# One-hot columns of two embedding tables: one 512-wide VectorE instruction, or two of 256

## The chip, the cores and the metric

The kernel runs on one core of a Trainium2 chip. The metric is the device time of one execution, in microseconds (us). Three runs of the kernel before took 456.76, 458.08 and 462.0 us; the median is 458.08 us.

## The reference, cut to what matters

```python
# ids: (2048, 32) int32; tbl_f: (rows_f, 128) float32, rows_f is 1000, 1250, 12500 or 125000
e = jnp.stack([tbl_f[ids[:, f]] for f in range(32)], axis=1)      # (2048, 32, 128)
dot = jnp.einsum('bnd,bmd->bnm', e, e)                            # all pairs of the 32 vectors
z = dot[:, iu, ju]                                                # upper triangle, 496 numbers a row
h = jnp.concatenate([z, dense_ctx], axis=1)                       # 496 + 16 = 512
h = jnp.maximum(h @ W_top1 + b_top1, 0.0)                         # 512 -> 512
h = jnp.maximum(h @ W_top2 + b_top2, 0.0)                         # 512 -> 256
y = h @ W_top3                                                    # 256 -> 1
```

## The kernel before, in words

The batch of 2048 rows is cut into 8 blocks of 256 rows (`BLOCKS`, `BS`), each of two halves of 128. Every row needs 32 embedding vectors, and these come in two ways.

**Gathered tables.** 20 of the 32 features are fetched from device memory by indirect DMAs that the POOL queue issues (line 269): one instruction per feature and half, so 40 a block and 320 in all. They go in groups of four into five slots; POOL waits on `turned` before it fills a slot again, TensorE transposes each group (line 539) once its four transfers have landed, and ScalarE moves the result to `embT` (line 403).

**Looked-up tables.** The 12 others are small: nine of 1000 rows and three of 1250 rows. They are loaded once into SBUF. Each is cut into chunks of 125 table rows, so 8 or 10 chunks, and each is split into a high and a low part whose sum is the full value: ScalarE rounds (`round_high`, line 395), VectorE subtracts (`split_low`, line 305). A lookup is a matmul with a one-hot matrix: for chunk `c`, column `b` of the one-hot holds a 1 in the partition whose table row batch row `b` wants. The tables are taken in six pairs (`LOOKUPS`). VectorE makes the one-hots (`make_onehots`, lines 319 to 329) by comparing `row_sb`, where each batch row's index stands less the first row of the partition (`shift_rows`, line 310), with the constant `c`. One instruction does both tables of the pair, 2 x 256 columns; in the one pair whose tables have 8 and 10 chunks, the last two chunks are for one table alone and are 256 wide. A block thus has 52 such instructions, 50 of 512 and 2 of 256 columns.

The one-hots lie in a ring of 13 places (`RING`), each wide enough for both tables. They are handed over in units of up to four chunks: `onehot_ready` is raised once a unit, by its last instruction, and TensorE gives a unit's places back with `onehot_used` after its matmuls (line 526: two 256-column matmuls, high and low, for each chunk of each table). VectorE waits for that before it writes a place again.

**After the lookup** TensorE forms the pair products of each batch row (line 555), VectorE and ScalarE move half of them each to `dots_sb` (lines 335 and 419), DMAs spread them to device memory and read them back as the diagonals that the first layer wants (`pairs`), and the three layers follow (lines 565, 572 and 580). The order of all of this is written out by hand for each engine. VectorE's order in the first block is: split two tables, one-hots of one pair, split two more, and so on for six pairs. Later it is: one-hots of the rest of this block, shift, one-hots of the first three pairs of the next block, with the moves of the dots between them. The tables' loads take turns in three buffers, so the load of table `j` waits for `low_done` of table `j - 3`.

Of the kernel before, what the change touches and what calls it, by code (L numbers as in the profile page):

```python
# [9 lines left out]
ALU = mybir.AluOpType  # L10
# [17 lines left out]
RP = 125  # L28
CHUNKS = tuple(n // RP for n in LOOKED_ROWS)
# [13 lines left out]
RING = 13  # L43
# [41 lines left out]
def units_before(place):  # L85

    k, p = divmod(place - RING, PLACE_AT[ALL_UNITS])
    return ALL_UNITS * k + sum(at <= p for at in PLACE_AT[:-1])
# [14 lines left out]
def build(nc, ids, lookup_ids, lookup_counts, row_counts, first_rows, tables, dense, eye, w1, b1, w2, b2, w3, out):  # L103
    with ExitStack() as ctx:
        def sb(name, shape, dt=F32):
            return ctx.enter_context(nc.sbuf_tensor(name, shape, dt))
# [12 lines left out]
        row_sb = sb("row_sb", [P, NL, BS], F16)  # L119
        first_rows_sb = sb("first_rows_sb", [P, len(ALIKE)])  # L120
        onehot = sb("onehot", [P, RING, 2, BS], F32R)
# [154 lines left out]
        def _(dve):  # L276
# [42 lines left out]
            def make_onehots(k, i, units=slice(None)):  # L319

                for u, chunks in list(enumerate(UNITS[i]))[units]:
                    at = PLACE_AT[ALL_UNITS] * k + PLACE_AT[UNIT_AT[i] + u]
                    if at + len(chunks) > RING:
                        dve.wait_ge(onehot_used, units_before(at + len(chunks) - 1))
                    for slot, c in enumerate(chunks):
                        j0, j1 = (2 * i, 2 * i + 2) if c < CHUNKS[2 * i] else (2 * i + 1, 2 * i + 2)
                        inst = nc.vector.tensor_scalar(onehot[0:RP, (at + slot) % RING, j0 - 2 * i:2, :],  # L327
                                                       row_sb[0:RP, j0:j1, :], float(c), None, ALU.is_equal)
                    inst.then_inc(onehot_ready, 1)

            def move_dots(k, h):
# [15 lines left out]
            split_low(1)  # L347
            dve.wait_ge(rows_shifted, 1)
            make_onehots(0, 0)
            split_low(2)  # L350
            split_low(3)
            dve.wait_ge(row_loaded, DMA)
            shift([(n, max(j0, HEAD), j1) for n, (j0, j1) in enumerate(ALIKE)]).then_inc(rows_shifted, 1)
            make_onehots(0, 1)
            dve.wait_ge(rows_shifted, 2)
            for i in range(2, LOOKUPS):
                split_low(2 * i)
                split_low(2 * i + 1)
                make_onehots(0, i)
# [382 lines left out]
```

## Time and profile before

| | |
|---|---|
| median of three runs | 458.08 us |
| profiled execution, its own time | 457.94 us |
| its span, first to last instruction | 456.1 us |
| TensorE (PE) busy | 394.8 us, 87% |
| POOL busy | 325.5 us, 71% |
| VectorE (DVE) busy | 187.9 us, 41% |
| ScalarE (ACT) busy | 124.9 us, 27% |
| mean granted TensorE clock | 0.984 of full speed |

The span is 1.84 us shorter than the execution's own time; that part lies outside the first and last instruction. Busy time is the time inside instructions only, so an engine that issues one instruction after another with a pause between them looks idle in the pauses. Whether an engine bounds the kernel is seen from what it waits for, not from its share.

### The profile page before, as it was taken

How to read it: one execution, taken by the hardware profiler on the slowest of the kernel's cores; microseconds unless marked ns; L12 is line 12 of the kernel's file. 1: busy time of each engine (PE TensorE's matmuls, PEld its weight loads, DVE VectorE, ACT ScalarE, POOL GpSimd, SP SyncE). 2: the span in 40 equal slices, each digit the busy share in tenths (PEclk: the TensorE clock that was granted, in tenths of full speed). 3: DMA queues.
4: the chain of work that ended last, by engine and by line, in shares of the span. 5: the costliest groups of instructions: out<-in, count | busy, mean ns of one | idle time of the engine just before them, and what ended most of it. 6: DMA issues, size and time to landing. Idle time of an engine off the chain costs nothing.

```text
span 456.1 us, 14884 instructions
## 1 busy us (share of the span) xinstructions
PE 394.8 (87%) x6544; PEld 360.5 (79%) x6544; DVE 187.9 (41%) x479; ACT 124.9 (27%) x259; POOL 325.5 (71%) x324
## 2 busy tenths in 40 slices
PE   0387799999799989999799979999899988999566
PEld 0387688988799879888699869998799877987455
DVE  3699473743064432753064431553145432520000
ACT  2244322222122331323222321232222322223212
POOL 4788777777777777777777777777777777777300
PEclk9999999999899999999999998999999999999799
DMA  7888631733136131633136131452327231342330
GB/s 197 217 220 222 243 108 50 145 119 98 53 101 167 46 98 52 143 116 98 52 94 170 47 98 52 111 148 57 93 60 173 80 98 52 103 89 65 90 73 6
DMA packets 53415, 49.05 MB, mean 108 GB/s; under 512 B 42796, under 2 KB 43116, under 8 KB 53256
## 3 DMA queue, kind: packets, MB, share of 16 engines
q1 hardware_dynamic: 25720, 24.48, 19.7%
q0 software_dynamic: 10240, 20.99, 17.5%
q10 hardware_dynamic: 17424, 3.17, 3.9%
q8 instruction: 19, 0.31, 0.3%
q14 instruction: 12, 0.10, 0.1%
HBM read 40.15 MB, written 8.58 MB: 107 GB/s over the span
## 4 chain that ended last, share of the span: by engine, by line
POOL 55%; issue 18%; PE 12%; DMA 7%; DVE 4%; ACT 1%; ACTq 1%; POOLq 0%; SPq 0%
POOL gathered L269 55%; PE looked L526 5%; DMA place<-tbl 4%; PE dots L555 3%; DVE low L305 2%; DVE onehot L327 1%; PE trans L539 1%; PE hidden L565 1%; DMA first_rows_sb<-first_rows 1%; DMA gathered<-tbl,rows_all 1%; ACT high L395 1%; DMA counts_sb<-row_counts 1%; ACTq L206 1%; DMA pairs<-spread 1%; PE hidden L572 0%
## 5 line engine op out<-in xcount | busy, mean ns | idle before, releaser
L269 POOL DMA_INDIRECT gathered<-tbl,rows_all x320 | 325.3, 1016 | 101.8 <-issue 96.0
L526 PE MATMUL looked<-onehot,high 125*128 125x256 f32 x816 | 208.1, 294 | 24.4 <-DVE onehot L327 24.1
L526 PE MATMUL looked<-onehot,low 125*128 125x256 f32 x816 | 201.6, 286 | 0.0
L526 PEld LDWEIGHTS looked<-onehot,high 125*128 125x128 f32 x816 | 158.7, 194 | 27.2 <-DMA eye_sb<-eye 18.7
L526 PEld LDWEIGHTS looked<-onehot,low 125*128 125x128 f32 x816 | 159.0, 195 | 0.0
L327 DVE TENSOR_SCALAR onehot<-row_sb 125x512 fp32r<-125x512 f16 (+1 forms) x416 | 149.4, 429 | 15.6 <-PE looked L526 15.4
L539 PE MATMUL trans<-eye_sb,gathered 128*128 128x128 f32 x320 | 51.4, 284 | 26.0 <-DMA gathered<-tbl,rows_all 20.1
L403 ACT COPY embT<-trans 128x512 f32<-128x512 f32 x80 | 47.1, 589 | 88.8 <-PE trans L539 62.0
L411 ACT COPY embT<-looked 128x256 f32<-128x256 f32 x96 | 33.3, 398 | 129.3 <-PE looked L526 124.3
L539 PEld LDWEIGHTS trans<-eye_sb,gathered 128*128 128x128 f32 x320 | 36.2, 144 | 34.6 <-issue 25.1
L565 PE MATMUL hidden<-pairs,place 128*128 128x256 f32 (+1 forms) x288 | 61.6, 360 | 1.7 <-DMA pairs<-spread 1.5
L555 PEld LDWEIGHTS dots<-embT 128*32 128x32 f32 x4096 | 45.8, 112 | 18.5 <-issue 11.5
L555 PE MATMUL dots<-embT 128*32 128x32 f32 x4096 | 54.4, 202 | 3.9 <-issue 2.8
L565 PEld LDWEIGHTS hidden<-pairs,place 128*128 128x128 f32 x288 | 47.7, 190 | 6.7 <-DMA pairs<-spread 1.7
L335 DVE COPY dots_sb<-dots 128x512 f32<-128x512 f32 x16 | 11.1, 692 | 97.0 <-PE dots L555 97.0
L340 DVE COPY y_sb<-hidden 128x2 f32<-128x2 f32 (+1 forms) x9 | 1.4, 159 | 105.1 <-PE hidden L580 105.1
L572 PE MATMUL hidden<-place 128*128 128x256 f32 (+1 forms) x144 | 30.7, 358 | 0.9 <-ACT place L425 0.9
L425 ACT ACTIVATE place<-hidden,b_sb 128x256 f32<-128x256 f32 (+1 forms) x36 | 16.1, 450 | 48.8 <-PE hidden L565 48.8
L572 PEld LDWEIGHTS hidden<-place 128*128 128x128 f32 x144 | 23.9, 190 | 3.5 <-ACT place L425 1.3
L310 DVE TENSOR_SCALAR row_sb<-row_sb,first_rows_sb 128x768 f16<-128x768 f16 (+3 forms) x17 | 9.9, 623 | 37.6 <-DMA row_sb<-lookup_rows 37.6
L395 ACT CAST high<-place 125x1024 fp32r<-125x1024 f32 (+1 forms) x12 | 13.1, 1102 | 22.7 <-DMA place<-tbl 18.8
L305 DVE TENSOR_TENSOR low<-place,high 125x1024 fp32r<-125x1024 f32 (+1 forms) x12 | 15.3, 1284 | 6.9 <-DMA first_rows_sb<-first_rows 4.0
(15 smaller groups left out, 39.1 us busy)
## 6 DMA issues: line engine op xcount, KB each, us to landing
spread<-dots_sb SPq DMA_DIRECT2D x62, 128.0 KB
row_sb<-lookup_rows SPq DMA_DIRECT2D x7, 768.0 KB
gathered<-tbl,rows_all POOLq DMA_INDIRECT x320
place<-tbl SPq DMA_DIRECT2D x9, 448.0 KB
pairs<-spread SPq DMA_DIRECT2D x56, 32.0 KB
pairs<-spread ACTq DMA_DIRECT2D x56, 32.0 KB
place<-tbl SPq DMA_DIRECT2D x3, 560.0 KB
place<-w SPq DMA_DIRECT2D x1, 1024.0 KB
```

The costliest lines, as they stand in the source:

```text
L269: nc.gpsimd.indirect_dma_start(out=gathered[:, n % SLOTS, j, :], out_offset=None, in_=tables[f], in_offset=bass.IndirectOffsetOnAxis(ap=ro ...
L305: nc.vector.tensor_tensor(low[0:RP, part], raw[:, j % RAW, 0:CHUNKS[j] * P], high[0:RP, part].bitcast(F32), ALU.subtract).then_inc(low_don ...
L327: inst = nc.vector.tensor_scalar(onehot[0:RP, (at + slot) % RING, j0 - 2 * i:2, :], row_sb[0:RP, j0:j1, :], float(c), None, ALU.is_equal)
L395: nc.scalar.copy(high[0:RP, CHUNK_AT[j] * P:CHUNK_AT[j + 1] * P], raw[:, j % RAW, 0:CHUNKS[j] * P]).then_inc(high_done, 1)
L403: nc.scalar.copy(embT[:, HALVES[h], GROUP * g:GROUP * (g + 1)], trans[:].rearrange("p f b -> p b f")).then_inc(trans_free, 1)
L411: inst = nc.scalar.copy(embT[:, HALVES[h], NG + 2 * i:NG + 2 * i + 2], looked[i % BANKS][:, :, HALVES[h]].rearrange("p f b -> p b f"))
L425: nc.scalar.activation(dst[:, c, cols], hidden[u % 2][:, cols], ACT.Relu, bias=bias[:, c:c + 1]).then_inc(relu_done, 1)
L526: inst = nc.tensor.matmul(looked[i % BANKS][:, j - 2 * i, :], part[0:RP, cols], onehot[0:RP, place, j - 2 * i, :], start=(c == 0 and j == ...
L539: inst = nc.tensor.transpose(trans[:, j, :], gathered[:, n % SLOTS, j, :], eye_sb[:])
L555: inst = nc.tensor.matmul(dots[32 * s:32 * s + 32, t, :], e, e, start=True, stop=True)
L565: inst = nc.tensor.matmul(hidden[c % 2][:, cols], w1_sb[:, r, c * P:(c + 1) * P], pairs[:, r, cols], start=(r == 0), stop=(r == PLANES - 1))
L572: inst = nc.tensor.matmul(hidden[c % 2][:, cols], w2_sb[:, r, c * P:(c + 1) * P], h1T[:, r, cols], start=(r == 0), stop=(r == C1 - 1))
```

## The change

For each chunk the kernel before issues one comparison over both tables of the pair. The changed kernel loops over the two tables and issues one comparison of 256 columns for each table that has the chunk. Values, places in the ring, units, semaphores and every other engine's program stay as they were; the last instruction of a unit still raises `onehot_ready`.

```diff
                     for slot, c in enumerate(chunks):
-                        j0, j1 = (2 * i, 2 * i + 2) if c < CHUNKS[2 * i] else (2 * i + 1, 2 * i + 2)
-                        inst = nc.vector.tensor_scalar(onehot[0:RP, (at + slot) % RING, j0 - 2 * i:2, :],
-                                                       row_sb[0:RP, j0:j1, :], float(c), None, ALU.is_equal)
+                        for j in (2 * i, 2 * i + 1):
+                            if c < CHUNKS[j]:
+                                inst = nc.vector.tensor_scalar(onehot[0:RP, (at + slot) % RING, j - 2 * i, :],
+                                                               row_sb[0:RP, j, :], float(c), None, ALU.is_equal)
                     inst.then_inc(onehot_ready, 1)
```

## Rows read from the trace of the kernel before

**Rows 1.** The page, part 4: the chain that ended last.

```profile
POOL 55%; issue 18%; PE 12%; DMA 7%; DVE 4%; ACT 1%; ACTq 1%; POOLq 0%; SPq 0%
```

**Rows 2.** All waits: engine and line, what it waited for, total us, times, longest.

```profile
POOL gathered L269 <- issue: 96.0, 315, 0.3
...
PE looked L526 <- DVE onehot L327: 24.1, 6, 18.8
PE trans L539 <- DMA gathered<-tbl,rows_all: 20.1, 11, 3.2
...
POOL gathered L269 <- PE trans L539: 1.2, 4, 0.3
```

**Rows 3.** Line 269 alone: count, ns min/median/max, first and last start.

```profile
L269 POOL DMA_INDIRECT gathered<-tbl,rows_all x320: 940/945/2196, 5.0 to 426.6; - x160
```

**Rows 4.** POOL in order of time, 50 to 60 us: start, duration, instruction, idle before.

```profile
51.98 0.94 POOL L269 DMA_INDIRECT gathered<-tbl,rows_all  x1 [0.30 <-issue]
...
58.22 0.94 POOL L269 DMA_INDIRECT gathered<-tbl,rows_all  x1 [0.30 <-issue]
```

**Rows 5.** POOL in order of time, 63 to 68 us.

```profile
63.58 1.09 POOL L269 DMA_INDIRECT gathered<-tbl,rows_all  x1 [0.30 <-issue]
...
67.76 1.08 POOL L269 DMA_INDIRECT gathered<-tbl,rows_all  x1 [0.30 <-issue]
```

**Rows 6.** VectorE in order of time; equal instructions in a row are merged (x16).

```profile
62.34 5.68 DVE L327 TENSOR_SCALAR onehot<-row_sb 125x512 fp32r<-125x512 f16 x16
```

**Rows 7.** VectorE in the head of the kernel, a split of a table.

```profile
31.79 1.21 DVE L305 TENSOR_TENSOR low<-place,high 125x1024 fp32r<-125x1024 f32 x1
```

**Rows 8.** POOL in the head: one of the nine gathers that meet a split, and the last.

```profile
31.92 1.90 POOL L269 DMA_INDIRECT gathered<-tbl,rows_all  x1 [0.30 <-issue]
...
46.69 2.20 POOL L269 DMA_INDIRECT gathered<-tbl,rows_all  x1 [0.30 <-issue]
```

**Rows 9.** POOL: the second of seven gathers that meet a shift.

```profile
95.14 1.35 POOL L269 DMA_INDIRECT gathered<-tbl,rows_all  x1 [0.30 <-issue]
```

**Rows 10.** Single 512-column one-hots of one run; the second row is three after the first.

```profile
151.41 0.41 DVE L327 TENSOR_SCALAR onehot<-row_sb 125x512 fp32r<-125x512 f16 x1
...
152.41 0.47 DVE L327 TENSOR_SCALAR onehot<-row_sb 125x512 fp32r<-125x512 f16 x1
```

**Rows 11.** The last 256-column one-hot of the first block, and what follows it at once.

```profile
43.88 0.28 DVE L327 TENSOR_SCALAR onehot<-row_sb 125x256 fp32r<-125x256 f16 x1
44.08 1.48 DVE L305 TENSOR_TENSOR low<-place,high 125x1280 fp32r<-125x1280 f32 x1
```

**Rows 12.** VectorE by line and shape: count, busy us, mean ns.

```profile
L327 DVE TENSOR_SCALAR onehot<-row_sb 125x512 fp32r<-125x512 f16 x400 | 145.0, 433 | 15.6 <-PE looked L526 15.4
...
L327 DVE TENSOR_SCALAR onehot<-row_sb 125x256 fp32r<-125x256 f16 x16 | 5.0, 353 | 0.0
```

**Rows 13.** Line 269 in stretches of 40 gathers: stretch, its length, POOL busy, count.

```profile
4.00:63.50 59.50, 46.35 (x40) 1.00 0.77 208
...
168.30:220.20 51.90, 39.74 (x40) 1.00 0.38 96
...
sum 424.00, POOL 325.25; mean POOL 40.66
```

**Rows 14.** TensorE and VectorE around the one-hots that are wanted soonest.

```profile
183.87 5.03 DVE L327 TENSOR_SCALAR onehot<-row_sb 125x512 fp32r<-125x512 f16 x14
...
185.67 0.28 PE L526 MATMUL looked<-onehot,low 125*128 125x256 f32 x1
```

**Rows 15.** The last gather, and the transposes behind it.

```profile
426.58 0.94 POOL L269 DMA_INDIRECT gathered<-tbl,rows_all  x1 [0.30 <-issue]
...
429.09 1.11 PE L539 MATMUL trans<-eye_sb,gathered 128*128 128x128 f32 x4 [0.75 <-DMA gathered<-tbl,rows_all]
```

**Rows 16.** The first transpose, and the first gather that reuses its slot.

```profile
29.47 0.60 PE L539 MATMUL trans<-eye_sb,gathered 128*128 128x128 f32 x4
...
34.12 1.80 POOL L269 DMA_INDIRECT gathered<-tbl,rows_all  x1 [0.30 <-issue]
```

## The prediction

> **What bounds the kernel now.** I read the chain of waits first, since busy shares mislead here: TensorE is busy 87% of the span and POOL only 71%, yet the chain that ended last runs through POOL for 55% and through "issue" for 18% [rows 1]. The list of waits says what that issue time is. Of the 320 gathers 315 have only a fixed pause of 0.30 us before them, 96.0 us in all, and POOL waited for TensorE 1.2 us in total [rows 2]. From 5.0 us to the last gather at 426.6 us [rows 3] it issues without a stop. TensorE in turn stood still 20.1 us for gathered rows [rows 2]: it is nearly as long as POOL, but it waits for it. After the last gather come its landing, the last transposes and the last block's layers, which hang on it [rows 15]. So the end moves by what the 320 gathers gain or lose, as long as TensorE keeps up.
>
> What VectorE does matters through this: **its instructions lengthen the gathers.** With VectorE idle, five gathers step from 51.98 to 58.22 us, 1.248 us each, 0.94 of it the gather [rows 4]. During a run of one-hots three step from 63.58 to 67.76 us, 1.393 each, every gather 1.09 [rows 5, 6]. The pause is 0.30 both times. What happens is plainest at a table split: one runs from 31.79 to 33.00 us [rows 7]; the gather that started at 31.92 ended at 33.82 [rows 8], 0.82 after the split's end, where a free gather takes 0.94. So a gather reaches, 0.12 us after its start, a point at which it waits until VectorE's present instruction is over, and then needs 0.82.
>
> The same explains the even 1.09. After one such point the next is 0.82 + 0.30 + 0.12 = 1.248 us later (to rounding). One-hots of 512 columns follow each other at (152.41 - 151.41) / 3 = 0.333 us [rows 10], and each gather also holds VectorE up a little: 1.393 - 4 x 0.333 = 0.06 us. The fourth border between instructions thus comes at 1.393, the third at 1.06 was missed, and the gather waits 0.145 us. The two engines are locked, four one-hots to a gather.
>
> The Trainium skill, SBUF — State Buffer, § Who interferes with whom, has it as a rule: a `tensor_scalar` in a two-port mode and GpSimd take a shared pair of ports exclusively, for a whole instruction. By that rule the trace agrees (1.09 against 0.94 us); it also infers that two-input instructions do not hold back descriptor making, and there the gather of 1.90 us [rows 8] decides the other way.
>
> **How much of it there is.** Gathers sum to 325.25 us [rows 13]; at the median 0.945 [rows 3] they would be 302.4, so 22.9 us are waits. Nine gathers meet splits in the head and take 0.13 to 1.25 us extra (the last of them the most, 2.20 in all [rows 8]), 6.4 together; seven meet shifts, as the one of 1.35 us [rows 9], some 2.0 together. The other 14.5 us belong to one-hots. Cross-check: 400 x 0.333 + 16 x 0.20 = 136.4 us of one-hots, a gather every 1.333 us of them, is 102 gathers x 0.145 = 14.8.
>
> **The change, part by part.**
>
> *VectorE's own time.* A 256-column one-hot exists: it lasts 0.28 us and the next instruction starts 0.20 us after it [rows 11]. A pair costs 0.40 in place of 0.333, and 400 of them [rows 12] cost 26.7 us more, 3.4 a block. VectorE is busy 187.9 of 456.1 us, so after the head this lies in its idle time. Nearest need: at 183.87 us VectorE starts a run whose first unit of four TensorE wants when it has done the unit before, at 185.67 + 0.12 [rows 14]. Now it is ready at 183.87 + 3 x 0.333 + 0.06 + 0.42, about 185.35; after, at 183.87 + 7 x 0.20 + 0.06 + 0.28 = 185.6, plus some 0.15 to be seen. That is about even; I take 0.1 us, seven times, 0.7 us on TensorE (0 to 2). Within a pair of tables TensorE needs 16 matmuls x 0.12 = 1.92 us a unit and VectorE 1.66, so the supply keeps up.
>
> *The head.* Splits and one-hots follow each other on VectorE there, with short gaps. 50 pairs x 0.067 = 3.4 us, of which the gaps may take some: TensorE's first block is 0 to 3.4 us later; I take 2.5, as VectorE is seldom idle there. POOL does not feel it: the first slot that it reuses was free at 30.07, and it came at 34.12 us [rows 16], 4 us later.
>
> *Does TensorE keep up?* Its 20.1 us of waits for gathers are the reserve. 2.5 + 0.7 us of lateness and the 8.5 us by which gathers come earlier (next) leave 8.4. Cost on the path: 0 (if that cover were gone, lateness would count one for one).
>
> *The gathers.* Borders now come every 0.20 us. After a gather's point the sixth lies at 6 x 0.20 + 0.06 = 1.26 us, and the next point is at 1.248: the wait falls from 0.145 to 0.012. In between, the first gather that meets a run finds VectorE anywhere in an instruction and waits half of one, 0.10. The trace has no long narrow run, so bounds: below, no wait at all, 0; above, the seventh border, 1.46 - 1.248 = 0.212 a gather. I take 0.012, since every number in it is a row, and keep both. 816 x 0.20 = 163.2 us of one-hots, one gather each 1.20 us of them, is 136 gathers. There are about 50 runs (41 to 60, by how small a gap parts them): 50 x 0.10 + 86 x 0.012 = 6.0 us. In place of 14.5 that is **8.5 us less**. Splits and shifts keep their 8.4 us, give or take 2, as gathers meet them at other moments.
>
> *Nothing else* is issued more or less: no DMA, semaphore or matmul moves, and the queues of SP and ACT see a unit's flag at most 0.3 us later, behind waits that end elsewhere. The tail has no one-hots.
>
> **Sum**: 457.94 (the profiled execution, 0.14 under the median) - 8.5 = **449.4 us**. Its own bounds are 446 (no entry waits, luck with the splits) and 453.
>
> **The rivals.**
>
> *The sixth border is missed.* It is reached with 12 ns to spare. If the pitch in long narrow runs is under 0.198, or VectorE's hold-up under 0.048 us, it comes too early and the gather waits for the seventh. Then a gather per 1.40 us of one-hots, 117 of them: 50 x 0.10 + 67 x 0.212 = 19.2 us, 4.7 more than now: 462.6 us, and 464 with TensorE's lateness shown. For: the margin is thin, and the 0.20 rests on eight places. Against: those round to 0.20 each, and any delay of VectorE only moves a border later. Chance 0.18.
>
> *No lock.* Waits are scattered, half an instruction each: 136 x 0.10 = 13.6 us, 0.9 less than now: 457.0. For: shorter steps slip more easily. Against: the wide ones keep step within 0.01 us [rows 5]. Chance 0.22.
>
> *VectorE becomes the bound.* All 26.7 us land on the end: 484.6. For: TensorE waits 24.1 us for one-hots [rows 2]. Against: 18.8 of these are one wait, the start, and all six are in the head. With the rest of TensorE's lateness together 0.05. The rule that speaks for it is in the Trainium skill, VectorE: DVE Perf Modes, § The TRN2 errata: SBUF latency is exposed once per instruction, so make tiles of at least 512 elements. The trace agrees on the price (0.40 against 0.333); its table, 58 cycles and half the columns, would give 0.39 against 0.33, an estimate from that page.
>
> *The narrow form runs in a slower mode.* The rows at 0.28 us against 0.41 exclude it: 256 columns fewer save 0.13 us, at 0.52 ns each.
>
> **How the numbers follow.** Forecast 0.55, no lock 0.22, missed border 0.18, VectorE or TensorE late 0.05. The range takes 446 from the forecast's low end and reaches over the second case to the missed border's 463; what is left out is about 0.15. Faster by over 1% (below 453.5; 1% is about what a measurement of this kernel tells from no change): the forecast but for its tail, 0.55. Within 1%: no lock and half of the missed border, 0.28. Slower: the other half and late VectorE, 0.17.
>
> **What would show it.** Line 327: 816 instructions, 0.28 us each, 0.20 apart, 0.26 where a gather holds one up. Gathers inside runs at 0.94 to 0.96, stepping 1.26; 1.15 to 1.16 would be the missed border, a spread between 0.94 and 1.14 no lock. Line 269 in total near 317 us. POOL still waits for nothing but issue; TensorE's waits for gathers fall to 8 to 12 us. I am wrong if the gathers' total doesn't move, or if it moves and the end does not.

## The result, and the profile after

The changed kernel takes 453.88 us, the median of six runs, against 458.13 us before: a ratio of 0.9886 with a 95% interval of 0.9846 to 0.9926 (the two medians alone give 0.9907). Runs of a second series, on a chip where both kernels were slower, gave 0.9899 (0.9858 to 0.9939). So it is about 1% faster: 4.2 us where 8.5 were forecast, inside the stated range. The runs that lay visibly apart from the others are left out of the ratios; the only profile of head_only, below, is of such a run.

The page of the changed kernel, its busy times and its two groups of interest; lines after 327 have moved down by one.

```profile
PE 403.2 (89%) x6544; PEld 369.5 (82%) x6544; DVE 224.3 (50%) x879; ACT 125.2 (28%) x259; POOL 318.1 (70%) x324
...
L269 POOL DMA_INDIRECT gathered<-tbl,rows_all x320 | 317.9, 993 | 101.7 <-issue 96.0
...
L328 DVE TENSOR_SCALAR onehot<-row_sb 125x256 fp32r<-125x256 f16 x816 | 185.6, 302 | 5.0 <-PE looked L527 4.7
```

VectorE works 36 us longer, the 320 gathers 7.4 us shorter (325.3 before). The waits:

```profile
POOL gathered L269 <- issue: 96.0, 315, 0.3
...
PE looked L527 <- DVE onehot L328: 22.6, 5, 18.0
...
PE trans L540 <- DMA gathered<-tbl,rows_all: 9.9, 6, 2.9
...
POOL gathered L269 <- PE trans L540: 1.2, 4, 0.3
```

POOL still never stops, as in [rows 2]. TensorE's waits for gathers have halved, 20.1 to 9.9 us: the rows come earlier, and TensorE itself is busy 8.4 us longer (403.2 against 394.8 us; a second profile of the kernel before has 400.0, so part of this differs from execution to execution). It waits no longer for one-hots than before (22.6 against 24.1 us), so no cost of VectorE's 36 us is seen on the path. The chain that ended last, in this profile and in a second one of the changed kernel:

```profile
PE 38%; POOL 27%; issue 10%; DVE 9%; DMA 8%; ACTq 3%; SPq 2%; ACT 1%
```

```profile
POOL 53%; issue 18%; PE 15%; DMA 6%; DVE 6%; ACT 1%; ACTq 1%; POOLq 0%; SPq 0%
```

In the kernel before POOL has 55% of it [rows 1]. Here it is TensorE once and POOL once: the two are now about equally long, and POOL is no longer the bound alone.

What a gather meets inside a run of one-hots, POOL in order of time, and VectorE at the same time (single rows of a run of equal instructions):

```profile
180.60 1.03 POOL L269 DMA_INDIRECT gathered<-tbl,rows_all  x1 [0.30 <-issue]
181.94 1.02 POOL L269 DMA_INDIRECT gathered<-tbl,rows_all  x1 [0.31 <-issue]
183.26 1.03 POOL L269 DMA_INDIRECT gathered<-tbl,rows_all  x1 [0.30 <-issue]
```

```profile
181.34 0.41 DVE L328 TENSOR_SCALAR onehot<-row_sb 125x256 fp32r<-125x256 f16 x1
...
181.67 0.48 DVE L328 TENSOR_SCALAR onehot<-row_sb 125x256 fp32r<-125x256 f16 x2
181.86 0.28 DVE L328 TENSOR_SCALAR onehot<-row_sb 125x256 fp32r<-125x256 f16 x1
182.06 0.28 DVE L328 TENSOR_SCALAR onehot<-row_sb 125x256 fp32r<-125x256 f16 x1
182.26 0.28 DVE L328 TENSOR_SCALAR onehot<-row_sb 125x256 fp32r<-125x256 f16 x1
182.47 0.28 DVE L328 TENSOR_SCALAR onehot<-row_sb 125x256 fp32r<-125x256 f16 x1
182.67 0.40 DVE L328 TENSOR_SCALAR onehot<-row_sb 125x256 fp32r<-125x256 f16 x1
182.99 0.27 DVE L328 TENSOR_SCALAR onehot<-row_sb 125x256 fp32r<-125x256 f16 x1
```

Gathers step 1.33 us and take 1.02 to 1.03, between the 1.09 of before [rows 5] and the 0.95 of the forecast. 123 of the 320 have that length. The one-hots are 0.20 us apart, as forecast, but once per gather one lasts 0.41 and the next starts 0.33 later (181.34 to 181.67): VectorE is held up 0.13 us, not 0.06. Six steps and the hold-up are 6 x 0.20 + 0.13 = 1.33 us, which is the sixth border; the wait is 0.08. The one-hots thus make the gathers wait 10.3 us in all, where the kernel before has 14.5: 4.2 us less. The other 3.2 of the 7.4 us come from splits and shifts met at other moments.

Then the end. The last gather starts at 419.1 us (426.6 in [rows 3]), 7.5 earlier, the last four transposes at 421.67 (429.09 in [rows 15]). But behind them come 30.5 us, where the kernel before has 27.0. TensorE in the tail of the changed kernel, the two bursts of layer 1, and the granted clock (the number after the counts) of stretches there:

```profile
428.75 5.45 PE L566 MATMUL hidden<-pairs,place 128*128 128x128 f32 x32 [0.36 <-DMA pairs<-spread]
...
440.01 6.58 PE L566 MATMUL hidden<-pairs,place 128*128 128x128 f32 x32 [0.30 <-issue]
```

```profile
418.00:425.00 7.00, 5.08 (x129) 0.54 0.26 51
429.00:432.50 3.50, 3.50 (x19) 0.55 0.54 155
432.50:439.00 6.50, 3.93 (x34) 1.00 0.27 41
439.00:445.50 6.50, 6.20 (x30) 0.50 0.00 0
```

In the kernel before the same bursts took 4.3 us (from 436.60 to 440.90, with a gap) and 3.84:

```profile
436.60 2.05 PE L565 MATMUL hidden<-pairs,place 128*128 128x128 f32 x16 [0.80 <-DMA pairs<-spread]
438.85 2.05 PE L565 MATMUL hidden<-pairs,place 128*128 128x128 f32 x16 [0.20 <-ACT place L425]
...
446.67 3.84 PE L565 MATMUL hidden<-pairs,place 128*128 128x128 f32 x32 [0.69 <-DMA pairs<-spread]
```

TensorE had stood idle for 2.9 us ahead of 419.19 us, and at about 418.5 its clock went from 2.4 to 1.2 GHz and came and went from there on. So two things stand between the 8.5 us of the forecast and the 3.9 us by which the two profiled executions differ: the last gather gained 1.0 us less, and the tail lost 3.5. The experiments ask whether the lock is what moves the gathers, what sets the hold-up, and whether the tail belongs to the change.

### The profile page after: what moved, and what is told of

Its sections match the earlier page's. It is cut to its first block, busy times and chain, and to the rows that moved or that the text cites. A ratio compares the mean times of both kernels' runs of the same rounds, so it can differ in the third digit from the quotient of the medians.

```text
span 452.2 us, 15284 instructions
## 1 busy us (share of the span) xinstructions
PE 403.2 (89%) x6544; PEld 369.5 (82%) x6544; DVE 224.3 (50%) x879; ACT 125.2 (28%) x259; POOL 318.1 (70%) x324
## 4 chain that ended last, share of the span: by engine, by line
PE 38%; POOL 27%; issue 10%; DVE 9%; DMA 8%; ACTq 3%; SPq 2%; ACT 1%
POOL gathered L269 27%; PE looked L527 18%; PE hidden L566 7%; PE dots L556 6%; DVE onehot L328 5%; PE trans L540 4%; ACTq L206 3%; DVE low L305 2%; DMA row_sb<-lookup_rows 2%; PE hidden L573 2%; DMA spread<-dots_sb 2%; SPq L206 2%; PE hidden L581 1%; DMA lookup_rows<-lookup_row 1%; DMA gathered<-tbl,rows_all 1%
## 5 line engine op out<-in xcount | busy, mean ns | idle before, releaser
L269 POOL DMA_INDIRECT gathered<-tbl,rows_all x320 | 317.9, 993 | 101.7 <-issue 96.0
L527 PE MATMUL looked<-onehot,high 125*128 125x256 f32 x816 | 210.9, 296 | 23.3 <-DVE onehot L328 22.6
L328 DVE TENSOR_SCALAR onehot<-row_sb 125x256 fp32r<-125x256 f16 x816 | 185.6, 302 | 5.0 <-PE looked L527 4.7
L527 PEld LDWEIGHTS looked<-onehot,high 125*128 125x128 f32 x816 | 160.4, 197 | 26.3 <-issue 24.5
L566 PE MATMUL hidden<-pairs,place 128*128 128x256 f32 (+1 forms) x288 | 65.7, 381 | 0.7 <-DMA pairs<-spread 0.4
L556 PE MATMUL dots<-embT 128*32 128x32 f32 x4096 | 55.7, 201 | 4.5 <-issue 3.4
L566 PEld LDWEIGHTS hidden<-pairs,place 128*128 128x128 f32 x288 | 52.0, 211 | 5.5 <-DMA pairs<-spread 0.5
L540 PEld LDWEIGHTS trans<-eye_sb,gathered 128*128 128x128 f32 x320 | 36.9, 145 | 22.1 <-issue 14.5
```

The lines of the kernel that those rows point to most:

```text
L269: nc.gpsimd.indirect_dma_start(out=gathered[:, n % SLOTS, j, :], out_offset=None, in_=tables[f], in_offset=bass.IndirectOffsetOnAxis(ap=ro ...
L527: inst = nc.tensor.matmul(looked[i % BANKS][:, j - 2 * i, :], part[0:RP, cols], onehot[0:RP, place, j - 2 * i, :], start=(c == 0 and j == ...
L540: inst = nc.tensor.transpose(trans[:, j, :], gathered[:, n % SLOTS, j, :], eye_sb[:])
L556: inst = nc.tensor.matmul(dots[32 * s:32 * s + 32, t, :], e, e, start=True, stop=True)
L566: inst = nc.tensor.matmul(hidden[c % 2][:, cols], w1_sb[:, r, c * P:(c + 1) * P], pairs[:, r, cols], start=(r == 0), stop=(r == PLANES - 1))
```

## The experiments

The theory at the start (the lock): a gather waits for the border between two of VectorE's one-hots, which are made two columns at a time (0.52 ns a column [rows 10, 11]), and the borders count from its last waiting point, plus a hold-up. Rivals: waits scattered at random; the gain coming from other moments of meeting the splits; the tail slower because the last gather is earlier.

### The changed kernel and the kernel before, once more

> The changed kernel as it is, again, for a narrower interval. Lock theory (a gather waits for the border between two VectorE instructions): the last gather starts 7 us earlier than before, as in its first profile, and the end moves by that less what TensorE's clock costs behind the last gather: ratio 0.985 to 0.990, 451 to 454 us. If the second profile shows the tail behind the last transpose at 27 us again (27.0 before, 30.4 in the first profile of the changed kernel), the lower granted clock there belongs to the single execution; if it is again 29 us or more, it belongs to the changed timing.

Measured: 455.51 us against 460.86 of the kernel before beside it, ratio 0.9899 (0.9858 to 0.9939). Last gather at 419.9 us, gathers 317.3 us in all; behind the last four transposes (422.85 us) 30.2 us of a span of 453.1. By the mark set above this spoke for the changed timing; the next run takes that back.

> The kernel before, profiled a second time. Clock theory: the 27.0 us behind its last transpose in the first profile were a favourable execution, in which both bursts of 32 layer-1 matmuls ran at the full granted clock (4.3 and 3.8 us); all profiles of other variants show 5.2 to 6.6 us each at times of half clock, whatever the one-hots. Then this one shows 29 to 31 us there, too. Rival, that an earlier last gather makes the tail slower: 27 us again. The gathers repeat: last one starts at 426 to 428 us, 325 us in total.

Measured: 459.77 us, ratio to the same kernel beside it 0.9987 (0.9946 to 1.0027). Its last gather started at 424.4 us, not 426 to 428, and the gathers took 323.1 us, not 325, so a profile of the same kernel moves this point by 2 us. Its tail, TensorE in order of time:

```profile
426.96 1.11 PE L539 MATMUL trans<-eye_sb,gathered 128*128 128x128 f32 x4 [0.51 <-DMA gathered<-tbl,rows_all]
...
434.46 5.47 PE L565 MATMUL hidden<-pairs,place 128*128 128x128 f32 x32 [0.77 <-DMA pairs<-spread]
...
445.44 5.44 PE L565 MATMUL hidden<-pairs,place 128*128 128x128 f32 x32 [0.30 <-DMA pairs<-spread]
```

The tail is 456.5 - 426.96 = 29.5 us, both bursts 5.4 to 5.5. Of the 3.5 us by which the first two profiles differ here, 2.5 are found between two executions of the kernel before. Averages of two profiles each: last gather 425.5 and 419.5 us, so 6.0 us earlier; tail 28.3 and 30.4. The theory's 29 to 31 us came, and the rival's 27 did not; but 30.4 against 28.3 leaves open whether some of the tail belongs to the change.

### Which blocks bring the gain

The new loop is used in some blocks and the old instruction in the others; the first kernel has `k > 0` here, the second `k == 0`.

```diff
                     for slot, c in enumerate(chunks):
+                        if k > 0:
+                            for j in (2 * i, 2 * i + 1):
...
+                        else:
+                            j0, j1 = (2 * i, 2 * i + 2) if c < CHUNKS[2 * i] else (2 * i + 1, 2 * i + 2)
...
```

> 256-wide one-hots in all blocks but the first, the old 512-wide ones in the first. Lock theory: gathers inside runs of one-hots take 1.02 in place of 1.09 us from block 1 on, 4 to 4.5 us off the gathers' total, the head as before: 453.5 to 455 us. Rival, that the gain comes from the head (splits met at other moments): 457 to 459 us.

Measured: ratio 0.9947 (0.9908 to 0.9987), 457.6 against 460.86 us. Last gather at 421.7 us; gathers inside runs 1.02 and 1.03 (99 of them); 320.4 us in all. The 453.5 to 455 us were meant for the chip of the first runs, 0.990 to 0.993 of the kernel before; the rival's 457 to 459 are 0.998 and more. The ratio lies between the two.

> 256-wide one-hots in the first block only. Lock theory: in the head the gathers gain 1 us from shorter waits inside one-hots and -1 to +3 us from meeting the splits at other moments; 3 us were gained there in the changed kernel's profile, so the last gather starts 1 to 3 us earlier and the time is 455 to 458 us. Rival, that the whole gain comes from the head: 453 to 454 us.

Measured: ratio 0.9964 (0.9922 to 1.0006), 459.5 us; last gather at 425.1 us, 322.5 us in all, inside runs still 1.08 to 1.09. The steady blocks bring 3.8 us of the last gather's 6.0, against the average of before; the head's 0.4 is inside the 2 us between two profiles, and its ratio does not part from 1. That the whole gain is the head's is refuted.

The gathers show more than the last start does. What each takes over 0.945 us, summed by the VectorE instruction that runs 0.12 us after its start, in us (shifts and the rest make 1.2 to 2.0 more):

| profile | one-hots, first 60 us | one-hots, behind | splits |
|---|---|---|---|
| before | 1.7 | 12.8 | 6.4 |
| before_again | 1.8 | 12.9 | 4.1 |
| steady_only | 1.9 | 8.6 | 5.5 |
| head_only | 1.3 | 13.0 | 3.9 |
| changed | 1.4 | 8.8 | 4.0 |
| after_again | 1.3 | 9.1 | 3.0 |

The one-hots' part repeats within 0.3 us and falls only where the new loop is: by about 4 us in the steady blocks and 0.4 us in the head. The splits' part differs by 2.3 us between two profiles of the kernel before. It is lower with the new loop in the head, but the sets nearly touch (4.1 and 4.0) and overlap once filled_after, below, is taken in (5.0), so how much of it belongs to the change stays open.

### What sets the hold-up: the width of the one-hots

In three kernels the one-hots from block 1 on cover only the first 224, 192 or 160 of their 256 columns, so their steps are shorter; the other columns keep what an earlier use left there. These have one profile and one run each. Shortened, against the changed kernel:

```diff
-  tensor_scalar(onehot[0:RP, place, j - 2 * i, :],     row_sb[0:RP, j, :],     float(c), None, ALU.is_equal)
+  tensor_scalar(onehot[0:RP, place, j - 2 * i, 0:224], row_sb[0:RP, j, 0:224], float(c), None, ALU.is_equal)
```

> From block 1 on each 256-wide one-hot covers only its first 224 columns (the others keep old values), so they follow each other 0.183 us apart in place of 0.2015. Lock theory with the hold-up of 0.12 us that the changed kernel shows: the sixth border after a gather's point lies at 6 x 0.183 + 0.12 = 1.22 us, before the next point at 1.248, so the gather waits for the seventh, 1.40: gathers inside runs 1.09 to 1.10 us, LONGER than the 1.02 of the full width, though VectorE works less; gathers in total 322 to 325 us, 456 to 458 us. Rival, waits scattered over half an instruction, or in proportion to VectorE's busy time: shorter than 1.02 us, total under 318 us, 451 to 453 us.

Measured: 0.97 to 0.98 us, 311.6 us in all, one run of 452.75 us. The fixed hold-up is refuted. The rival's three numbers all came; what speaks against scattered waits is that they are even (103 of the 276 gathers after the head have 0.97 or 0.98). POOL and VectorE of this kernel, single rows:

```profile
187.84 0.97 POOL L269 DMA_INDIRECT gathered<-tbl,rows_all  x1 [0.31 <-issue]
189.12 0.97 POOL L269 DMA_INDIRECT gathered<-tbl,rows_all  x1 [0.30 <-issue]
```

```profile
187.73 0.26 DVE L334 TENSOR_SCALAR onehot<-row_sb 125x224 fp32r<-125x224 f16 x1
187.92 0.26 DVE L334 TENSOR_SCALAR onehot<-row_sb 125x224 fp32r<-125x224 f16 x1
...
188.48 0.43 DVE L334 TENSOR_SCALAR onehot<-row_sb 125x224 fp32r<-125x224 f16 x1
188.83 0.26 DVE L334 TENSOR_SCALAR onehot<-row_sb 125x224 fp32r<-125x224 f16 x1
```

The steps are 0.185 us, but the held one costs 0.175 more (188.48 to 188.83). Put on a common clock, with 0 at the moment at which the gather goes on (0.82 us before its end), the one-hot behind the held one starts at 0.99 us with 512 columns, at 0.86 with 256, at 0.84 with 224, and in the two kernels that follow at 0.82 with 192 and 0.81 with 160; nearly every gather inside a run has these numbers within 0.01 us (62 to 115 in each). Take off what the held one's own columns need at 0.52 ns each (0.27, 0.13, 0.12, 0.10, 0.08 us), and 0.72 us is left all five times. So the gather does not add a fixed time: it holds VectorE off until a fixed moment, and the one-hot held there then makes all its columns. Borders count from there, which I call the window. The two expectations that follow and the mixed version's write its end as 0.92 to 0.94 us after the waiting point. That is right for 256 columns only: it has their wait of 0.08 us in it, which the narrower ones do not have.

> From block 1 on each 256-wide one-hot covers only its first 192 columns (the others keep old values), 0.167 us apart. Window theory: VectorE is held off until 0.92 us after the gather's point, the second border after that lies at 0.92 + 2 x 0.167 = 1.25 us, just where the next gather's point is: gathers inside runs 0.945 to 0.955 us, unless the border is missed by a few ns; then 1.10 to 1.12. Rival, a fixed hold-up of 0.12 us: 7 x 0.167 + 0.12 = 1.29, gathers of 0.985 us.

Measured: 0.94 us for 217 of the gathers after the head, 309.4 us in all, last gather 411.9 us. The fixed hold-up's 0.985 is refuted; the window's 0.945 to 0.955 is nearly met, but gathers that do not wait at all are no test of where its end lies. One more thing shows here: the last gather starts 13.6 us earlier than in the kernel before on average, and the one run took 451.09 us, some 10 less than the kernel before beside it (461.52). Behind the last transposes lie 34.9 us, among them 3.3 in which TensorE waits for `pairs`, so that earlier gathers no longer move the end by their full gain.

> The same with the first 160 columns only, 0.150 us apart. Window theory: 0.92 + 2 x 0.15 = 1.22 us is missed and the third border at 1.37 counts: gathers inside runs 1.06 to 1.07 us, longer than with 192 and with 224 columns (0.975). Rival, a fixed hold-up of 0.12: 8 x 0.15 + 0.12 = 1.32, 1.02 us. Rival, waits scattered: shorter than with 192 columns.

Measured: 0.94 to 0.95 for most, 312.6 us in all, last gather 415.1 us, one run of 451.94 us. The number of the window theory, 1.06, fell, and so did both rivals: neither 1.02 nor less waiting than with 192 columns.

```profile
199.55 0.94 POOL L269 DMA_INDIRECT gathered<-tbl,rows_all  x1 [0.30 <-issue]
...
297.89 2.16 POOL L269 DMA_INDIRECT gathered<-tbl,rows_all  x1 [0.30 <-issue]
```

```profile
199.38 0.23 DVE L334 TENSOR_SCALAR onehot<-row_sb 125x160 fp32r<-125x160 f16 x1
199.53 0.30 DVE L334 TENSOR_SCALAR onehot<-row_sb 125x160 fp32r<-125x160 f16 x1
199.75 0.38 DVE L334 TENSOR_SCALAR onehot<-row_sb 125x160 fp32r<-125x160 f16 x2
```

Here the waiting point (199.67, 0.12 after 199.55) falls behind the end of one instruction (199.61), while the next is 0.14 us old. That one lasts 0.30 in place of 0.23 us: it is VectorE that waits, 0.07 us, not the gather. Of a step 0.067 us is fixed and the rest are the columns at 0.52 ns, 0.083 us for 160. It looks as if a gather that comes in the fixed part goes through; with 160 columns that part is nearly half of the step and with 512 a fifth. This was formed on these traces; no run tests it by itself. And it is not the whole: four gathers of this kernel do not get in at the next border though one-hots go on evenly, and wait 0.30, 0.45, 0.60 and 1.22 us, over two to eight of them (297.89 above is the longest). Why they miss is open.

### The mode of the instruction

> From block 1 on each 256-wide one-hot becomes one of 250 columns written in five rows of 50 with a step of 51 (five columns left out, one of each row displaced; the first block is as in the changed kernel), a shape for which the engine should take one element a cycle. Lock theory: the gathers' waits come from the mode in which VectorE takes two elements a cycle. If this shape runs at one element a cycle (0.33 us apart in place of 0.20), VectorE is busy with one-hots 1.6 times as long, and yet the gathers inside its runs take 0.94 us, total of line 269 309 to 311 us. TensorE then waits for one-hots in the steady blocks (a unit of four chunks takes 2.65 us against 1.92 of matmuls), so the time may be anywhere from 450 to 475 us. Rival, that any VectorE instruction holds gathers back: 1.1 us and more each.

Shortened; the kernel leaves out six of 256 columns and displaces others.

```diff
+  tensor_scalar(onehot[0:RP, place, j - 2 * i, 0:255].rearrange("p (a b) -> p a b", a=5)[:, :, 0:50],
+                row_sb[0:RP, j, 0:250].rearrange("p (a b) -> p a b", a=5), float(c), None, ALU.is_equal)
```

Measured: the one-hots run at half the rate, 0.32 us apart, about 1.0 ns a column in place of 0.52, and VectorE and POOL at the same time look like this:

```profile
185.05 14.80 DVE L334 TENSOR_SCALAR onehot<-row_sb 125x250 fp32r<-125x250 f16 x46
```

```profile
185.93 0.94 POOL L269 DMA_INDIRECT gathered<-tbl,rows_all  x1 [0.30 <-issue]
187.18 0.94 POOL L269 DMA_INDIRECT gathered<-tbl,rows_all  x1 [0.30 <-issue]
...
198.43 0.95 POOL L269 DMA_INDIRECT gathered<-tbl,rows_all  x1 [0.30 <-issue]
```

VectorE works without a pause for 14.8 us and eleven gathers pass at 0.94 to 0.95. That is the plain test of the cause: what holds gathers back is not that VectorE makes one-hots, but that it makes them two columns at a time. It does not say that this mode alone holds gathers back: the splits, which read two tensors, take 1.05 ns a column (1.48 - 1.21 us for 256 more [rows 7, 11]) and still do [rows 8]. Gathers sum to 309.5 us and the last starts at 413.3, yet the run takes 456.45 us (the kernel before beside it 458.05, one run each): TensorE now has no wait for gathers at all, and waits for one-hots instead.

```profile
PEld looked L536 <- DVE onehot L334: 17.7, 34, 1.1
PE looked L536 <- DVE onehot L334: 10.1, 22, 0.8
```

### A version drawn from the window

The plan: two narrow and one wide one-hot end at 0.74 us after the waiting point, VectorE goes on at 0.93, and one wide one later, at 1.26, comes the border for a gather due at 1.25. This kernel computes everything (the lines taken out are left away):

```diff
+  split = (at + slot) % 3 == 0 and j1 - j0 == 2
+  for a0, a1 in (((j0, j0 + 1), (j0 + 1, j1)) if split else ((j0, j1),)):
+      inst = nc.vector.tensor_scalar(onehot[0:RP, (at + slot) % RING, a0 - 2 * i:a1 - 2 * i, :],
+                                     row_sb[0:RP, a0:a1, :], float(c), None, ALU.is_equal)
```

> Complete computation. Every third place of the ring is made by two 256-wide one-hots, the others by one of 512. Window theory, drawn from the traces so far: after its waiting point a gather also holds VectorE off for a stretch that ends 0.92 to 0.94 us later, and then every border counts from there. Two narrow and one wide instruction end at 0.74, VectorE starts again at 0.93, and one wide one later, at 1.26, comes the border that the next gather needs at 1.25: waits of 0.01 to 0.02 us in place of 0.08 (all narrow) and 0.145 (all wide). Most gathers inside runs 0.95 to 0.97 us, gathers in total 310 to 313 us (317.5 all narrow), the last gather 5 us earlier than with all narrow, ratio to the kernel before 0.975 to 0.982. Rival, a fixed hold-up per gather and borders at whole multiples of a mean pitch, or waits scattered: the total lies between those of the two pure kernels, 318 to 325 us, ratio 0.99.

Measured: 451.44 us against 461.52, ratio 0.9793 (0.9745 to 0.984). Of 276 gathers after the head 152 take 0.95 or 0.96 us, 314.2 in all, last one at 416.6. That is a little over the 310 to 313 expected (some gathers fall out of step, 1.13 to 1.18 us), and outside the rival's 318 to 325. POOL and VectorE, in step:

```profile
180.68 0.95 POOL L269 DMA_INDIRECT gathered<-tbl,rows_all  x1 [0.30 <-issue]
181.94 0.96 POOL L269 DMA_INDIRECT gathered<-tbl,rows_all  x1 [0.30 <-issue]
```

```profile
181.28 0.61 DVE L329 TENSOR_SCALAR onehot<-row_sb 125x512 fp32r<-125x512 f16 x1
181.81 0.48 DVE L329 TENSOR_SCALAR onehot<-row_sb 125x256 fp32r<-125x256 f16 x2
182.20 0.41 DVE L329 TENSOR_SCALAR onehot<-row_sb 125x512 fp32r<-125x512 f16 x1
182.54 0.61 DVE L329 TENSOR_SCALAR onehot<-row_sb 125x512 fp32r<-125x512 f16 x1
```

The pattern repeats each 1.26 us, as planned, two wide and two narrow ones, but not in the planned order: the held instruction is itself wide and costs 0.20 us more (181.28 to 181.81), and the gather goes on at the end of a narrow one. The one behind the held one starts 0.99 us after the gather has gone on (181.81 - 180.81, with rounding), the number that 512 columns have in the kernel before, though narrow ones are mixed in here. That bears the window out in a mix; the length of the period came out in part by luck.

### The clock in the tail

56 matmuls of the lookup's kind, whose results nobody reads, fill the places of the tail where TensorE stands idle: 20 ahead of the last but one group of transposes, 14 ahead of layer 3, the others by twos and fours.

```diff
+            def fill(n):
+                for _ in range(n):
+                    nc.tensor.matmul(looked[0][:, 0, :], high[0:RP, 0:P], onehot[0:RP, 0, 0, :], start=True, stop=True)
```

> The kernel before with 56 extra matmuls (results unused, into a free PSUM bank) at places of the tail where TensorE stood idle. Clock theory: if idleness ahead of them is why the last layers run at half clock, the two bursts of layer 1 take 4.3 and 3.8 us always, and the time falls by 2 to 4 us. Rival: the extra matmuls sit in the way of the path and the time rises by 0 to 3 us.

Measured: ratio to the kernel before 0.9975 (0.9941 to 1.0008); bursts 5.5 and 3.7 us. No gain that can be measured, and the first burst is not the short one that the theory had.

> The changed kernel with the same extra matmuls. Clock theory: 2 to 4 us off the changed kernel's time, and the difference to the kernel before with the same extra matmuls is the gathers' own 7 us, ratio of the two 0.984 to 0.986. Rival as for the other: no gain or up to 3 us more.

Measured: ratio 0.9836 (0.9782 to 0.9891), 453.31 us; bursts 5.2 and 3.7 us. The interval overlaps that of the changed kernel without filling, so its own gain is not shown.

> Every third place made by two 256-wide one-hots, with the same extra matmuls. If the clock theory holds, 2 to 4 us less than without them, ratio to the kernel before 0.970 to 0.975; if not, 0.979 to 0.985.

Measured: 448.22 us, ratio 0.9754 (0.9703 to 0.9805), the fastest of all; the interval takes in both what was expected with the theory and without it. In its profile the granted clock stayed at 2.4 GHz through the whole tail:

```profile
418.00:425.00 7.00, 4.85 (x271) 1.00 0.19 29
425.00:430.00 5.00, 4.78 (x41) 1.00 0.40 111
430.00:435.60 5.60, 4.49 (x38) 1.00 0.32 48
435.60:440.00 4.40, 3.94 (x33) 1.00 0.00 0
```

and the bursts took 3.9 and 3.8 us, where the same kernel without filling has 6.6 and 5.4; its tail is 26.3 us in place of 30.5. The second burst is 3.7 or 3.8 us in all three filled profiles and 5.3 to 6.6 in all the others but the first profile of the kernel before; the first burst is short in one of the three. So filling the idle places goes with a full clock behind them, in the second burst each time and in the first once. In time the three ratios moved by 0.003 to 0.006, each less than its interval.

## Why the prediction was right, and where not

- *POOL bounds the kernel, VectorE's extra time is hidden.* Right. VectorE worked 36 us more, and POOL waited for TensorE 1.2 us before and after. The sixth group of transposes, in the head, came 0.3 us later, where 2.5 had been allowed. But TensorE's cover is thin: the chain that ended last is TensorE's in one of two profiles.
- *A gather waits until VectorE's present instruction is over.* Right for one-hots made two columns at a time, in all but a few gathers, and shown by the slower form: 14.8 us of one-hots without a break, gathers at 0.94 and 0.95. The four long waits with 160 columns do not fit it.
- *The sixth border at 1.26 us, wait 0.012.* This is the step that failed. The border is the sixth, but it lies at 1.33: the hold-up is 0.13 us and not the 0.06 that the wide ones showed. It is no constant; the hold lasts to a fixed moment, whatever instruction meets it. I had taken one number from one width and carried it to another. The wait is 0.08, and 123 gathers have it: 9.8 us where 1.0 was put down.
- *Entering a run costs half an instruction, 5.0 us; splits and shifts keep their 8.4.* Both too dear. All waits together are 317.9 - 302.4 = 15.5 us. One-hots have 10.3 of them, 0.5 more than those 123 gathers; splits and shifts have the other 5.2. So one-hots gave back 4.2 us where 8.5 were forecast, and 3.2 came from a term put down as unchanged, which moves by 2.4 us between two profiles of the kernel before. That the gathers came to 317.9 us, near the 317 forecast, is luck: errors of opposite sign.
- *The tail has no one-hots*, so nothing was put down for it. It took 30.5 us in place of 27.0. The step went wrong in taking one execution's tail for the kernel's: a second profile of the kernel before has 29.5. With 28.3 and 30.4 on average, 2.1 us remain between the two kernels, which is no more than the 2.5 between two executions of one.
- *The sum.* Last gather 1.0 us later than forecast and tail 3.5 us longer are the 4.5 us between 449.4 and 453.9.
- *The rivals.* Neither the missed border (1.15 us gathers) nor scattered waits were seen; inside the narrow runs nearly all gathers step at 1.33. The rule of at least 512 elements (the Trainium skill, VectorE: DVE Perf Modes, § The TRN2 errata) was right on VectorE's own price, 36 us more here, and would have led the wrong way on the time, since VectorE is not what ends last.
- The rule of the exclusive ports (the Trainium skill, SBUF — State Buffer, § Who interferes with whom) says that whoever starts first has them for its whole instruction. The traces agree for VectorE's instructions with the port mode; a gather holds them only for stretches: VectorE starts four more instructions while one gather runs (182.06, 182.26, 182.47 and 182.67 us, beside the gather of 181.94 to 182.96).

## What to carry to other kernels

Where POOL issues indirect DMAs back to back and sets the pace, the cost of VectorE's instructions that take two columns at a time is not their time but where their borders fall against the gather's fixed rhythm; look at the start-to-start distance of the gathers in a run of such instructions, and choose widths that put a border just behind it. Before a margin of 12 ns is trusted, work out the hold-up at the new width: here the next start came 0.72 us and the held one's own columns after the gather went on. Once POOL has gained a few microseconds, read the chain again, as another engine may have become as long. And a tail at the mercy of TensorE's granted clock wants two profiles before its length is carried into a sum.

## What was not expected of the hardware

- A gather's effect on VectorE in the middle of a run: behind the held instruction the next one starts 0.99, 0.86, 0.84, 0.82 and 0.81 us after the gather has gone on, for 512, 256, 224, 192 and 160 columns. Less the held one's columns this is 0.72 us each time, and from 512 to 224 columns a shorter instruction is held up longer (0.06, 0.13, 0.175 us).
- A gather inside a run takes 1.09 us at 512 columns, 1.025 at 256, 0.975 at 224, 0.94 at 192 and 160, and 0.955 with two wide and two narrow ones in turn. In total 192 columns are best (309.4 us); with 160 (312.6) four gathers miss two to eight borders in a row, the longest for 1.22 us.
- Written in a shape of five rows of 50, the comparison takes 0.32 us for 250 columns, half the rate, and leaves gathers alone.
